# A five-part decoder of attentions and feed-forwards: expert outputs scaled by ACT and summed by POOL, and rotary queries packed into full 128-row blocks

## The chip, the cores and the metric

The kernel runs on one core of one Trainium2 chip. The metric is the time of one execution in microseconds (us), the median of several runs. The engines are called PE (TensorE, matmuls), DVE (VectorE), ACT (ScalarE), POOL (GpSimd) and SP (SyncE, which issues most DMAs).

## The reference

The input x is 16 batches of 128 rows of 256 numbers. Four layers follow, each an attention on a shared context and a feed-forward, each with a layer norm ahead of it and added to x. Everything is float32. The change touches two of these eight stages (the first feed-forward and the third attention) and the loading of weights for them.

First feed-forward: for every row t, every output column o has its own router over 8 experts, and the two largest of its 8 logits weigh the two experts' outputs at that column:

```
logits = (h @ router_w.T + router_b).reshape(T, O, E)          # O 256, E 8
w, sel = top_k(softmax(logits), 2); w = w / sum(w)
c[t, sel] += w
expert_out = einsum('th,eoh->teo', h, expert_w) + expert_b
final = einsum('te,teo->to', c, expert_out)
```

Here sel runs over experts for each (t, o), but c has only the axes t and e: the shares of all 256 columns are added up in c[t, e], 8 numbers per row, and these weigh the experts' outputs. Of two logits a and b, the share of a is sigmoid(a - b), which the kernel writes as sigmoid(2 (a - (a + b) / 2)).

Third attention (16 heads): a head's query is x Wq w_kc_q, 192 wide, turned by a rotary table over 192 dimensions (q cos + rotate_half(q) sin), and then multiplied by W_qr and W_kr, which the kernel folds into one 192 x 64 matrix per head. Scores are taken with the turned 64-wide context, then softmax, values from the same context, and a projection.

## The kernel before

All of x stays in SBUF as X, 16 tiles of 128 rows. Each of the eight stages is a function; stages follow one another, separated by barriers on all engines. Within a stage every engine has its own program, written out by hand, and semaphores tie them; the order of the work on each engine is the order of the calls in the code. A float32 matmul appears in the trace as two records of matmul and two of weight load.

**layer0_ffn (L775 and following).** Per tile: PE turns the normalised tile (L839) and then multiplies it by the router weights in four quarters of 512 columns (L846) into banks 0 to 3, each closed by a bias matmul of 3 rows in bf16 (L848, the float32 bias is split into three bf16 parts); then the same with the expert weights into banks 4 to 7. ACT copies the four logits quarters to SBUF (L888; buffers prb and prT in turn). DVE finds the two largest of the 8 logits at each column with a ladder of maximum and minimum operations (L932 to L949) and their mean, "half" (L953). POOL subtracts half from all 2048 logits (L817), ACT takes the sigmoid of all of them in one operation (L895), DVE makes the mask of those that are not below the second largest (L974), POOL multiplies by the mask (L821), and DVE sums over the columns to 8 shares per row (L958). Eight DVE operations then add share times expert output, read from PSUM, to X (L964). DVE does the sums of a tile after the ladder of the next. Of the 16 tiles 12 run in a hardware loop, two tiles per turn.

load_f0 (L618) loads the biases and both weights during the first attention; its last six DMAs on SP (L626) wait for POOL's split of the biases at that stage's end.

**latent_attn and rotary_tiles (L1078, L1333).** latent_attn loads and folds weights for the second and the third attention. For the third: L1121 folds W_qr and W_kr (32 matmuls of 96 columns), L1127 the values with the projection, L1149 the queries (32 matmuls of 192 columns, 16 copies by ACT, L1166). rotary_tiles then goes through 16 tiles. The 192 query dimensions of a head are two halves of 96 (f = 0, 1), and a group g of 8 holds two heads. Per group: queries (L1452: 8 matmuls, weights of 128 x 96) into bank 4 or 5; DVE multiplies the bank by the cosine and by the sine table (L1369, L1370, 96 rows x 512); POOL adds the two (L1346, two operations); rotated (L1462: 4 matmuls with 96 rows and 64 columns, two column halves of the array in turn) gives the turned queries in the 64 dimensions of the keys, in banks 6 and 7; ACT copies them (L1411). Then come scores (L1179), the largest (L518), exponentials (L559), the reciprocal of the sums (L523), shares by POOL (L553), transposes of the probabilities (L1470), values (L1185) and the projection (L1190). The softmax of a tile runs beside the queries of the next.

Of the kernel before, what the change touches and what calls it, by code (L numbers as in the profile page):

```python
# [35 lines left out]
def const_layout():  # L36

    at, off = {}, 0
    for name, n in (("ident", P), ("ones", P), ("group", P), ("below", P), ("causal", P), ("pair", 2),
                    ("cosk", DC), ("sink", DC), ("cosq", 2 * P), ("sinq", 2 * P), ("digits", 4 * DIGITS), ("first", E2)):  # L40
        at[name] = (off, n)
        off += n
# [12 lines left out]
def place_values():  # L55
# [8 lines left out]
    return c  # L64


def const_values():
# [27 lines left out]
    s, k = table(2 * HQ)  # L95
    put("cosq", np.concatenate([k.T[:HQ], k.T[HQ:]], 1), HQ)

    put("sinq", np.concatenate([s.T[HQ:], -s.T[:HQ]], 1), HQ)

# [53 lines left out]
def build(nc, ins, out, xrows, yrows):  # L153
    ctx = ExitStack()
    with ctx:
# [456 lines left out]
        b16 = A.take(2 * N0 // P).rearrange("p (m n) -> p m n", m=2)  # L612
        parts = A.take(3 * N0 // P).bitcast(BF16).rearrange("p (k m n) -> p k m n", k=3, m=2)
        b3 = A.take(N0, 3).bitcast(BF16)
        ones3 = A.take(P // 2, 3).bitcast(BF16)
        AFTER_F0 = A.at
# [12 lines left out]
        def split_bias(pool):  # L629
# [3 lines left out]
            pool.wait_ge(G["b"], 32)  # L633
            for k in range(3):
                st(pool.tensor_copy(parts[:, k, :, :], b16))
                st(pool.tensor_tensor(b16, b16, parts[:, k, :, :], ALU.subtract))
# [138 lines left out]
        def layer0_ffn():  # L775
            S = sems("f0", "bn seen mv var rstd xn xT xnT lg lgs net mid sub exps me mask fin ce eo xo pl")
# [5 lines left out]
            xTs = [xnT[:, :, :], A.take(KC * P).rearrange("p (c s) -> p c s", c=KC)]  # L782
            L = [b[:, :, :].rearrange("p h t -> p (h t)").rearrange("p (e o) -> p e o", e=E0) for b in (prb, prT)]
            A0 = Arena()
            EX = [A0.take(N0).rearrange("p (e o) -> p e o", e=E0) for _ in range(2)]
            MS = A0.take(N0).rearrange("p (e o) -> p e o", e=E0)
# [3 lines left out]
            hi1, mid1, lo1, low1, sm, half = (experts(1)[:, 0, :] for _ in range(6))  # L790
            ce = A.take(E0)
# [1918 lines left out]
```

## Time and profile before

| | us |
|---|---|
| median of 3 runs | 2187.43 (2185.8 to 2188.16) |
| profiled execution | 2184.95 |
| its span, first to last instruction | 2181.5 |
| PE busy | 1846.0 (85%) |
| DVE busy | 1269.7 (58%) |
| POOL busy | 866.6 (40%) |
| ACT busy | 765.0 (35%) |

The busy shares are means over eight stages with different limits, so each stage is looked at in its own window. Windows and times inside a stage are counted from the first instruction. Where two operations of one engine overlap at their ends, what counts in a sum is the pitch, from one start to the next, and not the duration.

### The profile page before, as it was taken

What the parts mean: (1) busy time and instruction counts of PE and PEld (TensorE: products, weight loads), DVE (VectorE), ACT (ScalarE), POOL (GpSimd) and SP (SyncE); (2) the same over time, 40 slices, a digit from 0 to 9 for tenths busy, and PEclk for the clock granted to TensorE, in tenths of its full rate; (3) what the DMA queues carried; (4) which work ended last, traced back from release to release, by engine and by line L of the source; (5) the groups of instructions that cost most, each with busy time, mean ns of one, the idle gap of its engine ahead of it and who ended that gap; (6) DMA issues with size and microseconds to landing.
All of it is one profiled execution on the core that took longest, in us unless ns stands there. A gap on an engine that the chain in (4) does not pass through costs nothing. (4 is left out here: it accounts for less than half of the span.)

```text
span 2181.5 us, 32140 instructions
## 1 busy us (share of the span) xinstructions
PE 1846.0 (85%) x11320; PEld 1243.4 (57%) x11341; DVE 1269.7 (58%) x2611; ACT 765.0 (35%) x2820; POOL 866.6 (40%) x856
## 2 busy tenths in 40 slices
PE   5998989895899995556999999997899979995695
PEld 4663323333777772225888888885555546664472
DVE  5776999995166647991545554443563235555434
ACT  4772221220256643332333333332111125661240
POOL 4663445542064434550555555553000013331345
PEclk8999999996699996556999999997799969996797
DMA  5000000003110000003000000001000000004253
GB/s 223 2 1 1 0 0 0 0 0 95 54 30 2 1 1 1 0 1 135 2 1 2 2 1 2 1 1 60 0 1 0 1 23 2 1 1 169 87 134 123
DMA packets 20743, 63.27 MB, mean 29 GB/s; under 512 B 4701, under 2 KB 13085, under 8 KB 18261
## 3 DMA queue, kind: packets, MB, share of 16 engines
q1 hardware_dynamic: 16228, 49.41, 6.3%
q0 software_dynamic: 4368, 11.93, 2.1%
q8 instruction: 89, 1.46, 0.3%
q14 instruction: 58, 0.47, 0.1%
HBM read 50.95 MB, written 10.35 MB: 28 GB/s over the span
## 5 line engine op out<-in xcount | busy, mean ns | idle before, releaser
L559 ACT ACTIVATE prb<-ps,nmx 128x128 f32<-128x128 f32 x1024 | 361.6, 376 | 97.9 <-DVE nmx L518 97.6
L553 POOL TENSOR_TENSOR prb<-prb,rden 128x512 f32<-128x512 f32 x256 | 265.9, 1039 | 318.3 <-DVE rden L523 318.2
L1346 POOL TENSOR_TENSOR arena<-arena 96x256 f32<-96x256 f32 x256 | 180.7, 725 | 211.7 <-DVE arena L1370 211.0
L559 ACT ACTIVATION_READ_ACCUMULATOR prb<-ps,nmx 128x1 f32 x1024 | 221.4, 216 | 0.0
L527 DVE COPY prT<-ps 128x512 f32<-128x512 f32 x192 | 130.4, 679 | 115.7 <-PE ps L573 114.3
L518 DVE TENSOR_REDUCE nmx<-ps 128x4 f32<-128x512 f32 x256 | 170.9, 679 | 35.3 <-PE ps L1179 34.1
L1369 DVE TENSOR_TENSOR arena<-ps,C 96x512 f32<-96x512 f32 x128 | 87.2, 682 | 162.2 <-PE ps L1452 162.2
L846 PE MATMUL ps<-arena 128*128 128x512 f32 x256 | 133.9, 647 | 27.2 <-DVE X L964 23.3
L573 PE MATMUL ps<-C,prb 128*128 128x128 f32 x768 | 124.0, 285 | 24.0 <-POOL prb L553 13.1
L846 PE MATMUL ps<-arena,xnT 128*128 128x512 f32 x256 | 130.2, 632 | 13.2 <-DVE X L964 9.4
L2068 PE MATMUL ps<-arena 128*128 128x512 f32 x256 | 121.4, 619 | 4.7 <-DVE arena L2205 4.3
L1452 PE MATMUL ps<-xnT,arena 128*96 128x128 f32 x1024 | 121.1, 274 | 0.5 <-ACT xnT L1399 0.5
L1190 PE MATMUL ps<-arena,cT 128*128 128x256 f32 x512 | 121.3, 386 | 0.0
L1452 PE MATMUL ps<-arena 128*96 128x128 f32 x1024 | 121.3, 274 | 0.0
L1452 PEld LDWEIGHTS ps<-arena 128*96 128x96 f32 x1024 | 114.3, 163 | 8.4 <-DVE arena L1370 7.3
L573 PEld LDWEIGHTS ps<-C,prb 128*128 128x128 f32 x768 | 87.2, 144 | 55.4 <-POOL prb L553 35.5
L1452 PEld LDWEIGHTS ps<-xnT,arena 128*96 128x96 f32 x1024 | 113.8, 163 | 7.9 <-DVE arena L1370 5.7
L1190 PEld LDWEIGHTS ps<-arena,cT 128*128 128x128 f32 x512 | 94.5, 192 | 16.1 <-issue 5.0
L821 POOL TENSOR_TENSOR arena<-arena 128x2048 f32<-128x2048 f32 x16 | 73.6, 4601 | 73.4 <-DVE arena L974 73.4
L530 DVE BATCH_NORM_STATS2 ST<-X 128x6 f32<-128x256 f32 x80 | 33.4, 417 | 105.1 <-PEq L1102 94.3
L548 POOL TENSOR_TENSOR RS<-VR,mhalf 128x1 f32<-128x1 f32 x80 | 44.8, 560 | 123.6 <-DVE VR L534 123.5
L2257 POOL MEMSET arena<- 128x1536 f32 x1 | 1.4, 1382 | 226.0 <-POOLq L2641 226.0
(334 smaller groups left out, 3645.9 us busy)
## 6 DMA issues: line engine op xcount, KB each, us to landing
y_rows<-prb SPq DMA_DIRECT2D x47, 128.0 KB, 1.8
arena<-in_ctx_pairs SPq DMA_DIRECT2D x4, 1024.0 KB, 7.9
arena<-in_w3gu SPq DMA_DIRECT2D x1, 4096.0 KB, 13.0
X<-in_x SPq DMA_DIRECT2D x1, 2048.0 KB, 9.3
arena<-in_w0r SPq DMA_DIRECT2D x1, 2048.0 KB, 14.4
arena<-in_w0e SPq DMA_DIRECT2D x1, 2048.0 KB, 19.0
arena<-in_w1o SPq DMA_DIRECT2D x1, 2048.0 KB, 13.0
arena<-in_w1q SPq DMA_DIRECT2D x1, 2048.0 KB, 23.5
```

What stands on the lines that cost most here:

```text
L518: dve.tensor_reduce(nmx[:, heads(b)], four(b), AX.X, ALU.max, negate=True).then_inc(S["mx"], 1)
L527: dve.tensor_copy(prT[:, heads(g % 4), :], four(4)).then_inc(S["prTs"], 1)
L553: pool.tensor_tensor(PR[k % 2][:, heads(b), :], PR[k % 2][:, heads(b), :], cols(rden[:, heads(b)], P), ALU.mult).then_inc(S["nrm"], 1)
L559: t = act.activation(PR[k % 2][:, h, :], ps[:, b, (h % 4) * P:(h % 4 + 1) * P], ACT.Exp, bias=nmx[:, h:h + 1], accum_out=sums[:, h:h + 1])
L573: t = pe.transpose(ps[:, 4, h * P:(h + 1) * P], PR[k % 2][:, 4 * b + h, :], ident)
L821: pool.tensor_tensor(EX[u], EX[u], MS, ALU.mult).then_inc(S["me"], 1)
L846: pe.matmul(ps[:, bank + q, :], xTs[u][:, c, :], w[:, (c * 4 + q) * 512:(c * 4 + q + 1) * 512], start=(c == 0), stop=False)
L1190: t = pe.matmul(ps[:, bank, 0:D], cT[:, c * P:(c + 1) * P], w[:, c * D:(c + 1) * D], start=(c == 0), stop=(c == 7))
L1346: pool.tensor_tensor(qr[:, u, f, :, :], qc[:, u, f, :, :], qs[:, u, 1 - f, :, :], ALU.add).then_inc(S["qs"], 1)
L1369: dve.tensor_tensor(qc[:, u, :, :, :], q, tab("cosq"), ALU.mult)
L1452: t = pe.matmul(ps[0:HQ, 4 + g % 2, (2 * f + k) * P:(2 * f + k + 1) * P], af[:, o:o + HQ], XN[p % 2][:, c, :], start=(c == 0), stop=(c == ...
L2068: t = pe.matmul(ps[:, z + j, :], wt[:, c * 1024 + f:c * 1024 + f + P], x[c], start=(c == 0), stop=(c == KC - 1))
```

## The change

**First feed-forward.** The order over tiles is written out, with a pipeline of up to four tiles; the hardware loop is gone. DVE now subtracts the second largest logit (GAP) and half (MID) from all 2048 logits and combines them as min(1e30 GAP, MID) in two halves: a logit below the second largest becomes hugely negative, so its sigmoid is zero and no mask is multiplied. ACT takes the sigmoid per expert with an accumulator, which gives the 8 shares without a reduction. ACT also multiplies the experts' outputs by the shares on their way from PSUM, eight operations of 256, and POOL adds the eight (1024, 512, 256 elements); DVE adds the sum to X. The expert bias is no longer added by PE to each quarter: the shares are turned by one small matmul (8 rows) and multiplied by the 8 x 256 biases, and DVE adds this from PSUM. Only the router bias is split, so three DMAs at the end of the first attention are left of six. Output banks are 4 to 6 in turn, bank 7 holds the turned rows and the bias results.

**Third attention.** It has its own function. The 16 heads' halves of 96 rows are repacked into 12 full blocks of 128 rows per half: of each four heads, two blocks hold the first 64 dimensions of two heads each, and a third holds the last 32 of all four. A tile has 6 groups of two blocks. Queries are 48 matmuls of 128 x 128 weights instead of 64 of 128 x 96. The second product needs every piece by itself: blocks of 64-row pieces take 4 matmuls (64 rows, 64 columns), blocks of 32-row pieces 8 (32 rows, 64 columns), 64 per tile instead of 32. DVE's and POOL's operations have 128 partitions and 6 groups instead of 96 and 8. The tables (512 KB) come with a DMA of their own in this stage instead of as a part of the constants. The inverses and shares of three blocks now stand together in the second group; the turned rows use bank 3, and the first queries of the next tile stand ahead of the scores.

The second feed-forward's code is the same in both kernels.

```diff
 def load_f0(sp):
-    for m, n in enumerate(("b0r", "b0e")):
-        sp.dma_start(b16[:, m, :], ins[n].rearrange("a (p n) -> (a p) n", p=P)).then_inc(G["b"], 16)
-    for n, t in (("w0r", rw), ("w0e", ew)):
+    sp.dma_start(b16, ins["b0r"].rearrange("a (p n) -> (a p) n", p=P)).then_inc(G["b"], 16)
+    for n, t in (("w0r", rw), ("w0e", ew), ("b0e", be)):
         sp.dma_start(t, ins[n]).then_inc(G["w"], 16)
     sp.wait_ge(G["bs"], 6)
     for k in range(3):
-        for m in range(2):
-            sp.dma_start(b3[k:k + 1, m * N0:(m + 1) * N0].rearrange("a (p n) -> a p n", p=P),
-                         parts[:, k, m, :]).then_inc(G["b3"], 16)
+        sp.dma_start(b3[k:k + 1, :].rearrange("a (p n) -> a p n", p=P), parts[:, k, :]).then_inc(G["b3"], 16)
...
+                pool.wait_ge(S["sc"], 4 * k + 4)
+                t = TS[k % 2]
+                pool.tensor_tensor(t[:, 0:4, :], t[:, 0:4, :], t[:, 4:8, :], ALU.add).then_inc(S["pl"], 1)
+                pool.wait_ge(S["pl"], 2 * k + 1)
+                pool.tensor_tensor(t[:, 0:2, :], t[:, 0:2, :], t[:, 2:4, :], ALU.add).then_inc(S["pl"], 1)
+                pool.wait_ge(S["pl"], 2 * k + 2)
+                pool.tensor_tensor(t[:, 0, :], t[:, 0, :], t[:, 1, :], ALU.add).then_inc(S["sum"], 1)
...
+            def outputs(k, q):
+                n = 4 * k + q
+                if n >= 3:
+                    pe.wait_ge(S["sc"], n - 2)
+                for c in range(KC):
+                    t = pe.matmul(ps[:, 4 + n % 3, :], XT4[:, k % 4, c, :], ew[:, (c * 4 + q) * 512:(c * 4 + q + 1) * 512], start=(c == 0), stop=(c == KC - 1))
+                t.then_inc(S["eo"], 1)
+            def shares(k):
+                pe.wait_ge(S["cs"], k + 1)
+                pe.wait_ge(S["xnT"], min(k + 3, TILES))
+                if k:
+                    pe.wait_ge(S["xp"], k)
+                pe.matmul(ps[0:E0, 7, 0:P], ce[k % 3], ident, start=True, stop=True).then_inc(S["c8"], 1)
+            def biases(k):
+                pe.wait_ge(S["c8s"], k + 1)
+                pe.matmul(ps[:, 7, D:2 * D], c8, be, start=True, stop=True).then_inc(S["bo"], 1)
+            rows(0)
+            for p in range(TILES + 2):
+                j = p - 2
                 for q in range(4):
-                    free(q)
-                    for c in range(KC):
-                        pe.matmul(ps[:, bank + q, :], xTs[u][:, c, :], w[:, (c * 4 + q) * 512:(c * 4 + q + 1) * 512],
-                                  start=(c == 0), stop=False)
-                    t = pe.matmul(ps[:, bank + q, :], ones3, b3[:, m * N0 + q * 512:m * N0 + (q + 1) * 512], start=False, stop=True)
-                    t.then_inc(sig, 1)
-            def logits(i, u):
-                pe.wait_ge(S["xnT"], i + 1)
-                def free(q):
-                    if q and not first(i):
-                        pe.wait_ge(S["lgs"], 4 * i + (q - 3))
-                maps(i, u, rw, 0, 0, free, S["lg"])
-            def outputs(i, u):
-                def free(q):
-                    if not first(i):
-                        pe.wait_ge(S["fin"], E0 * i + (2 * q + 2 - E0))
-                maps(i, u, ew, 1, 4, free, S["eo"])
-            def body(i, u):
-                if not last(i, 1):
-                    logits(i + 1, 1 - u)
-                outputs(i, u)
-                if not last(i, 2):
-                    turn(i + 2)
-            turn(0)
-            logits(0, 0)
-            turn(1)
-            steps(pe, body)
+                    if p < TILES:
+                        logits(p, q)
+                    if j >= 0:
+                        outputs(j, q)
+                    if q == 0 and j >= 0:
+                        shares(j)
+                    if q == 1 and j >= 0:
+                        biases(j)
+                    if q == 3 and p + 1 < TILES:
+                        rows(p + 1)
...
+                for e in (2 * q, 2 * q + 1):
+                    t = act.activation(TS[k % 2][:, e, :], ps[:, 4 + n % 3, (e % 2) * D:(e % 2 + 1) * D], ACT.Copy, scale=ce[k % 3][:, e:e + 1])
+                t.then_inc(S["sc"], 1)
+            def chosen(k):
+                if k >= 3:
+                    act.wait_ge(S["c8"], k - 2)
+                for e in range(E0):
+                    if e % 4 == 0:
+                        act.wait_ge(S["low"], 2 * k + e // 4 + 1)
+                    t = act.activation(GAP[:, e, :], GAP[:, e, :], ACT.Sigmoid, scale=2.0, accum_out=ce[k % 3][:, e:e + 1])
+                t.then_inc(S["cs"], 1)
+            columns(0)
+            for p in range(TILES + 2):
+                j = p - 2
+                for q in range(4):
+                    if p < TILES:
+                        keep(p, q)
+                    if j >= 0:
+                        scaled(j, q)
+                    if q == 0 and j >= 0:
+                        act.wait_ge(S["c8"], j + 1)
+                        act.activation(c8, ps[0:E0, 7, 0:P], ACT.Copy).then_inc(S["c8s"], 1)
+                if p + 1 < TILES:
+                    columns(p + 1)
+                if 1 <= p <= TILES:
+                    chosen(p - 1)
...
+            def choose(k):
+                l = L[k % 2]
+                if k:
+                    dve.wait_ge(S["cs"], k)
+                dve.tensor_tensor(GAP, l, bc(low1, E0), ALU.subtract).then_inc(S["gap"], 1)
+                net.need(12)
+                dve.tensor_tensor(MID, l, bc(half, E0), ALU.subtract).then_inc(S["mid"], 1)
+                dve.wait_ge(S["gap"], k + 1)
+                dve.wait_ge(S["mid"], k + 1)
+                for h in range(2):
+                    r = slice(4 * h, 4 * h + 4)
+                    dve.scalar_tensor_tensor(GAP[:, r, :], GAP[:, r, :], 1.0e30, MID[:, r, :], ALU.mult, ALU.min).then_inc(S["low"], 1)
+            stats_dve(dve, S, 0, 1.0)
+            normal_dve(dve, S, 0)
+            stats_dve(dve, S, 1, 1.0)
+            normal_dve(dve, S, 1)
+            for k in range(TILES + 3):
+                if k >= 3:
+                    added(k - 3)
+                if k < TILES:
+                    two_largest(k)
+                if k + 2 < TILES:
+                    stats_dve(dve, S, k + 2, 1.0)
+                if k < TILES:
+                    choose(k)
+                if k + 2 < TILES:
+                    normal_dve(dve, S, k + 2)
+                if 1 <= k <= TILES:
+                    biased(k - 1)
...
+            pe.wait_ge(S["wr"], 48)
+            for f in range(2):
+                for h in range(H):
+                    i, pp, v = seat(h)
+                    q = wqr[h // 8][:, h % 8, f * HQ:(f + 1) * HQ]
+                    m, r = 2 * i + pp, 64 * pp + 32 * v
+                    pe.matmul(ps[DC * v:DC * v + DC, f, m * DC:(m + 1) * DC], q[:, 0:64], kr[:, h, :], start=True, stop=True)
+                    t = pe.matmul(ps[r:r + 32, 2, (4 * f + i) * DC:(4 * f + i + 1) * DC], q[:, 64:HQ], kr[:, h, :], start=True, stop=True)
+            t.then_inc(S["f"], 1)
...
+    def blocks(g):
+        i = 2 * (g // 3)
+        return (((i, 0), (i, 1)), ((i, 2), (i + 1, 2)), ((i + 1, 0), (i + 1, 1)))[g % 3]
...
             def rotated(p, g):
-                n = G8 * p + g
-                if p and g == 4:
+                n = G6 * p + g
+                if p and g == 0:
                     pe.wait_ge(S["rTs"], 2 * p)
-                for f in range(2):
-                    pe.wait_ge(S["qs"], 2 * n + f + 1)
-                    for k in range(2):
-                        t = pe.matmul(ps[DC * k:DC * k + DC, 6 + g // 4, (g % 4) * P:(g % 4 + 1) * P], dm[:, f, 2 * g + k, :],
-                                      qr[:, g % 2, f, k, :], start=(f == 0), stop=(f == 1))
+                pe.wait_ge(S["qs"], 2 * n + 2)
+                for k in range(2):
+                    i, b = blocks(g)[k]
+                    early = (b == 2) == (i % 2 == 1)
+                    s = slice(i * P, (i + 1) * P)
+                    for f in range(2):
+                        x = qr[:, g % 2, f, k, :]
+                        if b < 2:
+                            for v in range(2):
+                                r = DC * (v if b == 0 else 1 - v)
+                                t = pe.matmul(ps[r:r + DC, 6 + b, s], da[DC * v:DC * v + DC, f, 2 * i + b, :], x[DC * v:DC * v + DC, :], start=(early and f == 0), stop=(not early and f == 1))
+                        else:
+                            for v in range(4):
+                                r = DC * (v % 2 if v < 2 else 3 - v)
+                                t = pe.matmul(ps[r:r + DC, 6 + v // 2, s], db[32 * v:32 * v + 32, f, i, :], x[32 * v:32 * v + 32, :], start=(early and f == 0), stop=(not early and f == 1))
                 t.then_inc(S["r"], 1)
...
+                if p < TILES:
+                    rotated(p, G6 - 2)
+                    rotated(p, G6 - 1)
                 if p:
                     project(p - 1, 1)
+                if p + 1 < TILES:
+                    queries(p + 1, 0)
                 if p < TILES:
-                    rotated(p, G8 - 2)
-                    rotated(p, G8 - 1)
                     scores(p, 0)
```

## Rows read from the trace of the kernel before

**Rows 1.** The windows: busy us and count of each engine, granted clock, DMA share, GB/s.
```profile
187.23:524.85 337.62, 293.03 (x648) 100.41 (x648) 318.57 (x405) 69.94 (x92) 165.14 (x45) 0.96 0.00 0
257.07:278.04 20.97, 18.84 (x44) 6.44 (x43) 19.98 (x26) 4.46 (x6) 10.50 (x4) 1.00 0.00 1
1227.71:1256.79 29.08, 29.08 (x268) 24.58 (x270) 14.29 (x29) 10.72 (x41) 15.69 (x21) 1.00 0.01 2
```

**Rows 2.** The timeline of DVE, one tile of the first feed-forward: start, us, engine, line.
```profile
263.61 0.42 DVE L915 BATCH_NORM_STATS2 st<-X 128x6 f32 x1
...
264.51 4.96 DVE L932 TENSOR_TENSOR arena<-prb 128x1024 f32<-128x1024 f32 x1
269.40 1.21 DVE L933 TENSOR_TENSOR arena<-prb 128x1024 f32<-128x1024 f32 x1
...
274.98 0.29 DVE L953 TENSOR_SCALAR arena<-arena 128x256 f32<-128x256 f32 x1
...
275.51 2.28 DVE L958 TENSOR_REDUCE arena<-arena 128x8 f32<-128x2048 f32 x1
278.04 4.38 DVE L964 SCALAR_TENSOR_TENSOR X<-ps,arena,X 128x256 f32 x8 [0.26 <-DVE arena L958]
282.46 2.29 DVE L974 TENSOR_TENSOR arena<-prb,arena 128x2048 f32<-128x2048 f32 x1
284.67 0.42 DVE L915 BATCH_NORM_STATS2 st<-X 128x6 f32 x1
```

**Rows 3.** The timeline around 494 us: POOL and DVE together.
```profile
493.89 5.29 POOL L821 TENSOR_TENSOR arena<-arena 128x2048 f32<-128x2048 f32 x1 [4.16 <-DVE arena L974]
...
494.74 5.52 DVE L933 TENSOR_TENSOR arena<-prT 128x1024 f32<-128x1024 f32 x1
```

**Rows 4.** The groups by line, second feed-forward, POOL: busy, mean ns, idle before.
```profile
L1566 POOL TENSOR_TENSOR arena<-arena 128x704 f32<-128x704 f32 x16 | 26.7, 1671 | 17.6 <-DVE arena L1550 17.6
...
L1558 POOL TENSOR_TENSOR arena<-arena 128x256 f32<-128x256 f32 x16 | 11.6, 724 | 54.5 <-DVE arena L1550 54.5
```

**Rows 5.** The timeline of ACT in the second attention: two exponentials with accumulator.
```profile
618.09 0.37 ACT L559 ACTIVATE prb<-ps,nmx 128x128 f32<-128x128 f32 x1
...
618.43 0.37 ACT L559 ACTIVATE prb<-ps,nmx 128x128 f32<-128x128 f32 x1
```

**Rows 6.** The timeline of PE, first and third feed-forward.
```profile
250.79 1.98 PE L846 MATMUL ps<-arena,xnT 128*128 128x512 f32 x4
...
253.02 1.98 PE L846 MATMUL ps<-arena,xnT 128*128 128x512 f32 x4
...
1579.27 3.60 PE L2068 MATMUL ps<-arena 128*128 128x512 f32 x8
```

**Rows 7.** The timeline of PE, one tile of the third attention.
```profile
1227.60 1.09 PE L1462 MATMUL ps<-arena 96*64 96x128 f32 x16
1228.63 2.05 PE L1179 MATMUL ps<-KVT,rT 64*128 64x128 f32 x32
1230.61 5.48 PE L1452 MATMUL ps<-arena 128*96 128x128 f32 x48
1236.02 0.66 PE L1462 MATMUL ps<-arena 96*64 96x128 f32 x8
1236.61 0.66 PE L1470 MATMUL ps<-C,prb 128*128 128x128 f32 x4
```

**Rows 8.** The timeline of PE, folding of the third attention's weights.
```profile
1000.24 2.82 PE L1121 MATMUL ps<-kfold,prb 64*96 64x64 f32 x16 [11.16 <-DMA kfold<-in_w2kr]
```

**Rows 9.** The timeline at the end of the first attention.
```profile
166.38 3.80 SPq L626 DMA_DIRECT2D arena<-arena  x6
...
168.73 0.42 DVE L544 TENSOR_TENSOR X<-ps,X 128x256 f32<-128x256 f32 x1 [2.41 <-PE ps L605]
172.57 0.43 DVE L915 BATCH_NORM_STATS2 st<-X 128x6 f32<-128x256 f32 x1 [3.41 <-PEq L2641]
```

**Rows 10.** The DMA issues by line: KB each, us from issue to landing.
```profile
C<-in_consts SPq DMA_DIRECT2D x1, 679.0 KB, 4.0
```

More of the change, by code:

```diff
@@ L775, in layer0_ffn @@
         def layer0_ffn():
-            S = sems("f0", "bn seen mv var rstd xn xT xnT lg lgs net mid sub exps me mask fin ce eo xo pl")
+            S = sems("f0", "bn mv var rstd xn xT xnT lg lgs net gap mid low cs eo sc c8 c8s bo pl sum xp xo")
             A = Arena(AFTER_F0)
@@ L789, in layer0_ffn @@
             hi2, mid2, lo2, low2 = experts(2), experts(2), experts(2), experts(2)
-            hi1, mid1, lo1, low1, sm, half = (experts(1)[:, 0, :] for _ in range(6))
-            ce = A.take(E0)
+            hi1, mid1, lo1, low1, both, half = (experts(1)[:, 0, :] for _ in range(6))
+            ce = [A.take(E0) for _ in range(3)]
+            c8 = A.take(P, E0)
             def bc(ap, n):
                 return ap.rearrange("p (a o) -> p a o", a=1).to_broadcast([P, n, D])
-            def steps(eng, body):
-                body(0, 0)
-                body(1, 1)
-                with eng.Fori(0, (TILES - 4) // 2) as k:
-                    for u in range(2):
-                        body(2 * k + (2 + u), u)
-                body(TILES - 2, 0)
-                body(TILES - 1, 1)
             with nc.Block() as block:
@@ L902, in _, with columns, keep @@
-                    columns(0, 0)
-                    for q in range(4):
-                        keep(0, 0, q)
-                    columns(1, 1)
-                    steps(act, body)
+                    def columns(k):
+                        act.wait_ge(S["xT"], k + 1)
+                        act.activation(XT4[:, k % 4, :, :], ps[:, 7, 0:D].rearrange("p (c s) -> p c s", c=KC), ACT.Copy).then_inc(S["xnT"], 1)
+                    def keep(k, q):
+                        act.wait_ge(S["lg"], 4 * k + q + 1)
+                        if k >= 2 and q == 0:
+                            act.wait_ge(S["mid"], k - 1)
+                        act.activation(L[k % 2][:, 2 * q:2 * q + 2, :], ps[:, q, :].rearrange("p (e o) -> p e o", e=2), ACT.Copy).then_inc(S["lgs"], 1)
@@ L947, in two_largest @@
                         j = net.go(dve.tensor_tensor(low1, lo1, mid1, ALU.max))
-                        net.need(max(j, m))
-                        n = net.go(dve.tensor_tensor(sm, low1, hi1, ALU.add))
+                        net.need(j)
+                        n = net.go(dve.tensor_tensor(both, low1, hi1, ALU.add))
                         net.need(n)
-                        if not first(i):
-                            dve.wait_ge(S["sub"], i)
-                        dve.tensor_scalar(half, sm, 0.5, None, ALU.mult).then_inc(S["mid"], 1)
@@ L1491, in scores @@
                                 pe.wait_ge(S["xo"], k)
+                        if a:
+                            pe.wait_ge(S["xnT"], min(k + 2, TILES))
                         latent_scores_pe(pe, k, a).then_inc(S["sc"], 1)
                     rows(0)
+                    queries(0, 0)
                     for p in range(TILES + 1):
-                        for g in range(G8):
+                        for g in range(1, G6):
                             if p < TILES:
```

407 lines of the change are left out of this document (211 added, 196 removed).

## The prediction

> **What bounds the kernel now.** I read the windows first, one for each of the two stages that are touched, then the timeline of one tile in each. The first feed-forward runs from its first comparison at 187.23 us to its last addition at 524.85 us, 337.6 us for 16 tiles. In one tile of it (20.97 us, from the first L964 of a tile to that of the next) DVE is busy 19.98 us and PE 18.84 us, so DVE is the bound and PE is close behind [rows 1]. DVE's order there is: statistics, the two L932/L933 comparisons, a ladder of smaller ones, half and normalise, one reduction (L958), eight L964, the mask L974 [rows 2]. What the reader is to see is that L932 takes 4.96 us where its twin L933 takes 1.21 us on the same shape. The reason stands in a pair of rows of a later tile: there L932 was first, POOL's L821 started while it ran and took 5.29 us, and the L933 behind it took 5.52 us, until 1.1 us after POOL's end [rows 3]. A DVE operation with two SBUF tensors and a POOL tensor operation exclude each other; POOL costs DVE 3.75 us per tile. During L817, the other large POOL operation, DVE reduces or reads PSUM (L958, L964) and loses nothing [rows 2].
>
> A steady tile of the rotary attention takes 29.08 us, with PE busy all of it at full clock (DVE 14.3, ACT 10.7, POOL 15.7 us) [rows 1]. It is PE's, and the question there is only how long PE's list is.
>
> **First feed-forward, DVE's list per tile.** By pitches, start to start [rows 2]: statistics 0.90; L933 and the ladder 5.58 (269.40 to 274.98); L932, without POOL in the way, at L933's 1.21; half and normalise 0.53 (274.98 to 275.51). These stay: 8.2. New: two broadcast subtractions of 2048 (GAP and MID) at L974's pitch of 2.21 (282.46 to 284.67): 4.42, and about 0.15 for their two semaphores. Two scalar_tensor_tensor of 1024: no row of that shape; no less than L933's 1.21 for a plain comparison of it, no more than four L964, 1.9; I take 1.22, since L933 has the same two SBUF inputs, together 2.45. Two additions of 256, one from PSUM: between a quarter of L933, 0.3, and one L964 with its start, 0.55; I take 0.35 each, 0.7. Sum 15.9. Gone: the reduction 2.53, eight L964 4.4, one mask 2.2 (with the 8.2 and POOL's 3.75 they make 21.1, which is the tile of today).
>
> POOL's list: instead of two operations of 2048, most of its 10.50 us per tile [rows 1], come sums of 1024, 512 and 256. Row 256 is 0.724, row 704 is 1.671 [rows 4]: 2.11 ns per element, hence 2.35, 1.26 and 0.72, together 4.3. They start when the last scaled quarter is ready, which is at about the boundary of DVE's iterations, where nothing but two-SBUF operations follow (the addition of the sum, L932, L933, the ladder). So unlike L817 they are not hidden: I charge them at 4.3, less 0.1 each (L933's own 1.21 ended 1.1 after POOL) and 0.2 for the PSUM addition: 3.8. Ends: 0 (all of it beside normalise, statistics and PSUM work) and 4.9 (with the root's 0.55). DVE per tile 15.9 + 3.8 = 19.7 against 20.97.
>
> PE's list: a logits quarter with bias 2.23 (250.79 to 253.02); an output quarter without bias 4 x 0.43 to 0.45 (eight L2068 in 3.60), 1.72 to 1.8 [rows 6]; times four, 15.8. The shares' transpose and the bias matmul with their switches 1.1; turning xn and the wait for ACT's last two scalings and the columns copy, three ACT operations of about 0.4, 1.3. PE 18.2, less than DVE's 19.7. The loop through both (rows need normalised xn, the comparisons need the fourth logits copy, 3 x 3.95 + 2.23, shares and bias 0.9 and a copy of 0.6 = 15.6 us into PE's tile) gives (15.6 + 15.9 + 4 + 1) / 2 = 18.3. ACT: eight sigmoids with accumulator at 0.34 (pitch at 128 elements [rows 5]) and an estimated 0.11 for 128 more elements: 3.6; eight scalings of 256 without accumulator at no more than that, 3.2 to 3.6; the copies, at most the 4.46 it has today [rows 1]; in all under 12 us. Its sigmoids start after the columns copy and are over before PE asks for the shares (3.6 against 3.95). What is queued behind the wait for them is four logits copies, which have 11 us of slack.
>
> Ends of the stage: DVE's first iteration, 15.2 long, frees PE's third tile at 187.2 + 15.2 + 0.9 = 203.3, and the third iteration starts 15.6 later, at 218.9 (DVE itself would be there at 218.7); 13 steps of 19.7 lead to 475.0; the last masks are ready 18.1 later, and then come sigmoids 2.4, scalings with a fourth output quarter at half clock 5.4, sums 4.5, addition 0.5: 506. That is 19 us earlier than 524.85.
>
> **Around it.** The six bias DMAs (3.80 us of issue, ending 170.18) become three; DVE's first instruction of the next stage stands 2.4 behind them at 172.57, but its own last was done at 169.15 [rows 9], so 1.0 is won, not 1.9. The constants shrink from 679 to 423 KB; at 679 KB in 4.0 us [rows 10] that is up to 1.5 us of the first wait, half of it likely: 0.8.
>
> **Rotary attention, PE's list per tile.** In records, two per fp32 matmul [rows 7]: 16 L1462 take 1.03 in one stretch (1227.60 to 1228.63) and 8 take 0.59, so 0.055 per record and 0.15 per stretch; 32 L1179 take 1.98; queries take 48 in 5.41, 0.112 per record. L1462 alternates two column groups and L1179 two row groups: both run two matmuls at once, at half the 0.112. Before: 128 query records 14.7; 64 of L1462 in seven stretches 4.6; the rest (turns, scores, values, project, rows) 9.8. After: 96 query records, 10.7 + six stretches of 0.06 = 11.05; a 128-column weight at the same pitch as a 96-column one, since the moving 128 columns set it. Rotated: 64 records on 64x64 quarters and 64 on 32-row pieces, at 0.055 each 7.1, six stretches 0.9: 8.0. Sum 28.9 to 29.0. The query matmuls saved (3.6) are spent on twice the rotated ones (3.4).
>
> That 0.055 for the 32-row pieces is the choice. Four row groups could run four at once: 0.028. One at a time: 0.107 to 0.112. I take two at once, because each matmul is two records on the same part of the array and the second must follow the first; with starts in order, no more than the tail of one and the head of the next can overlap, as in both rows above. The Trainium skill (TensorE: Matmul & The Clock Gate, "The mechanism") says matmuls start and end in program order, which by these rows' pitch gives the same 8.0. The skill (TensorEngine Tiling (Array Packing), "Key Properties") also says that a change of tiling mode drains the engine; the rows show 0.15 per stretch, and with six stretches for seven it changes nothing.
>
> DVE has six turns for eight, POOL 12 additions for 16; both fall. Following one tile by pitches, every rotated group finds its POOL result at least 2 us early, also behind the inverses that now stand in a row (DVE waits there until 5.6 us into the tile for the fourth exponential). So PE stays the bound: 0.1 per tile less, 1.6 in all. Against that the fold: 32 L1121 matmuls (64 records at 0.16 to 0.18, half clock [rows 8]) become 64 smaller ones; 128 records at 0.08 to 0.107 are 10 to 14 us for 10.4: +2, ends -1 and +4. The added 512 KB table lies behind the other weights and beside this. Together +0.4.
>
> **The sum.** -19 - 1.0 - 0.8 + 0.4 = -20.4. The profiled execution took 2184.95 (span 2181.5 and 3.45 around it), 2.5 below the median of 2187.43; it would come to 2164.6, the median to **2167**.
>
> **Rivals.**
> Four at once: the 32-row pieces at 0.028 save 1.76 per tile, 28 us: 2139; half of that, 2153. For it: four different row groups, two banks. Against: nothing here shows more than two at once. The Trainium skill (TensorE: Matmul & The Clock Gate, "Measured speedup vs the span model") gives 3.07 times for four row pieces, by which it would lie near the first figure.
> POOL's sums hidden: DVE at 15.9, then the 18.3 of the loop bounds; 12 to 13 tiles x 1.4 = 18 us more, 2149. Against: L932's 4.96 us.
> Small matmuls one at a time (slower): if the 32-row pieces, with four row groups, two column groups and two banks in turn, do not overlap, they cost 0.107: 64 x 0.052 = 3.3 per tile, 53 in all, 2220. It decides where the piece's record exceeds 0.055 + 20.4 / (16 x 64) = 0.075. For it: no row has this shape; against: both groupings that are there overlap [rows 7].
> Gain eaten in the first feed-forward: sums, root and added waits cost DVE the full 5.1 it saves, by POOL getting in between at every gap: 2186.
>
> **Chances.** Forecast 0.58 (its own range 2157 to 2177), four at once 0.17, hidden sums 0.08, gain eaten 0.10, one at a time 0.07. A measurement of this kernel can tell about 0.2% (4.4 us) from no change. Faster: the first three, 0.83, less the forecast's thin upper edge: 0.82; same 0.09; slower 0.09. The range 2142 to 2189 leaves out the slow rival and the outer half of the fast ones.
>
> **What would show it.** In the new first feed-forward: a tile of 19.7 us, DVE over 95% busy, L932 or the small comparisons stretched by the lengths of POOL's three sums, PE idle 1 to 2 us at the rows. If the sums are hidden, the tile is 18.3 and PE has no gap. In the rotary loop: a tile of 28.9 with PE full, 32-row records at 0.055 apart; 0.028 or 0.107 decides for a rival. The prediction is wrong if DVE or POOL shows up as what the rotated matmuls wait for, or if ACT's sigmoids delay the shares.

## The result and the profile after

The changed kernel takes 2118.37 us (median of 4 runs, 2115.62 to 2118.68) against 2186.61 (2185.74 to 2188.16) for the kernel before on the same chip: ratio 0.9684, 95% interval 0.9668 to 0.9701. It is 68 us faster; the forecast was 2167, 20 us faster. Direction right, size wrong, and the time lies 24 us below the range.

Windows of the changed kernel: the first feed-forward, one tile of it, the new part of the folding, one rotary tile (columns as in [rows 1]).

```profile
186.26:504.19 317.93, 281.63 (x648) 102.30 (x648) 295.07 (x344) 147.84 (x476) 170.22 (x62) 0.96 0.00 0
335.33:354.36 19.03, 17.80 (x43) 6.45 (x43) 18.72 (x23) 9.33 (x31) 12.19 (x4) 1.00 0.00 0
978.67:1002.57 23.90, 23.90 (x129) 14.67 (x129) 0.00 (x0) 0.00 (x0) 0.00 (x0) 0.50 0.64 272
1195.32:1221.00 25.68, 25.68 (x299) 21.67 (x298) 11.86 (x25) 10.50 (x41) 12.94 (x17) 1.00 0.01 2
```

The stage of the first feed-forward fell from 337.62 to 317.93 us, as forecast (19). The rotary tile fell from 29.08 to 25.68 where 28.9 to 29.0 was forecast; PE is full in both. In the two traces the rotary stage, from the last operation of the stage ahead to its own last addition, took 519.9 us before and 476.9 after: 43 of the 65 us by which the spans differ. The folding at its start takes 12 us more and the tile loop 55 us less.

PE's timeline in one rotary tile (start, us, engine, line, form, count), for [rows 7]:

```profile
1199.18 3.84 PE L1536 MATMUL ps<-arena 128*128 128x128 f32 x32
1202.95 0.68 PE L1553 MATMUL ps<-arena 64*64 64x128 f32 x16
1203.56 0.65 PE L1564 MATMUL ps<-C,prb 128*128 128x128 f32 x4
1204.05 1.95 PE L1536 MATMUL ps<-arena 128*128 128x128 f32 x16
1205.93 1.10 PE L1557 MATMUL ps<-arena 32*64 32x128 f32 x32
1206.96 1.09 PE L1564 MATMUL ps<-C,prb 128*128 128x128 f32 x8
```

By pitches, 16 records of the 64x64 pieces (L1553) take 0.61 us and 32 of the 32-row pieces (L1557) 1.03. A tile has four of the first and two of the second: 4.5 us, where the prediction had 8.0. The queries are near the forecast (16 records in 1.88, six times that 11.3, for 11.05). So the miss per tile is in the rotated matmuls: 3.5 us less, of which the queries take 0.2 back.

The folding, PE's timeline, for [rows 8]:

```profile
978.67 0.47 PE L1373 MATMUL ps<-kfold,prb 64*64 64x64 f32 x2 [10.80 <-DMA kfold<-in_w2kr]
979.08 0.42 PE L1374 MATMUL ps<-kfold,prb 64*32 64x64 f32 x2
979.42 0.47 PE L1373 MATMUL ps<-kfold,prb 64*64 64x64 f32 x2
```

A 64 wide and a 32 wide matmul take turns, 0.75 us a pair, 32 pairs: 23.9 us for 10.4 before.

The first feed-forward, DVE and POOL in the tile whose rows [rows 2] has for the kernel before:

```profile
335.33 1.22 DVE L943 TENSOR_TENSOR arena<-prb 128x1024 f32<-128x1024 f32 x1
336.46 1.22 DVE L944 TENSOR_TENSOR arena<-prb 128x1024 f32<-128x1024 f32 x1
...
340.79 2.46 DVE L956 TENSOR_TENSOR arena<-arena 128x256 f32<-128x256 f32 x1
343.28 1.37 DVE L958 TENSOR_TENSOR arena<-arena 128x256 f32<-128x256 f32 x1
344.69 0.83 DVE L960 TENSOR_TENSOR arena<-arena 128x256 f32<-128x256 f32 x1
...
335.42 7.54 POOL L815 TENSOR_TENSOR arena<-arena 128x1024 f32<-128x1024 f32 x1 [5.26 <-ACT arena L898]
343.04 1.34 POOL L817 TENSOR_TENSOR arena<-arena 128x512 f32<-128x512 f32 x1
344.45 0.79 POOL L819 TENSOR_TENSOR arena<-arena 128x256 f32<-128x256 f32 x1
```

Each of POOL's three sums stretches one comparison of 256 elements, whose own length is 0.42 where no sum stands beside it: 2.04 + 0.95 + 0.41 = 3.4 us of hold, where 3.8 was charged. What the reader is to see besides is L815: its record begins at 335.42, but it stretches no DVE operation until L956, that is until DVE, after eight instructions that follow each other without a gap, first stands still for a semaphore.

### The profile page after: what moved, and what is told of

Read it like the earlier page. It is cut to its first block and busy times, and to the rows that moved or that the text cites. A ratio compares the mean times of both kernels' runs of the same rounds, so it can differ in the third digit from the quotient of the medians.

```text
span 2116.9 us, 32936 instructions
## 1 busy us (share of the span) xinstructions
PE 1800.5 (85%) x11917; PEld 1203.8 (57%) x11917; DVE 1205.8 (57%) x2483; ACT 840.1 (40%) x3221; POOL 826.9 (39%) x808
## 5 line engine op out<-in xcount | busy, mean ns | idle before, releaser
L567 ACT ACTIVATION_READ_ACCUMULATOR prb<-ps,nmx 128x1 f32 x1024 | 228.1, 223 | 0.0
L1430 POOL TENSOR_TENSOR arena<-arena 128x256 f32<-128x256 f32 x192 | 135.2, 727 | 183.9 <-DVE arena L1454 183.9
L556 POOL TENSOR_TENSOR RS<-VR,mhalf 128x1 f32<-128x1 f32 x96 | 81.2, 846 | 189.6 <-DVE VR L542 189.5
L841 PE MATMUL ps<-arena 128*128 128x512 f32 x256 | 129.8, 631 | 9.1 <-ACT arena L882 9.1
L849 PE MATMUL ps<-arena 128*128 128x512 f32 x256 | 130.2, 635 | 0.0
L2171 PE MATMUL ps<-arena 128*128 128x512 f32 x256 | 122.2, 622 | 4.7 <-DVE arena L2308 4.3
L1453 DVE TENSOR_TENSOR arena<-ps,arena 128x512 f32<-128x512 f32 x96 | 65.9, 687 | 96.7 <-PE ps L1536 96.7
L538 DVE BATCH_NORM_STATS2 ST<-X 128x6 f32<-128x256 f32 x96 | 40.1, 418 | 119.3 <-PEq L1112 56.2
L1536 PE MATMUL ps<-xnT,arena 128*128 128x128 f32 x768 | 94.9, 280 | 0.5 <-ACT xnT L1482 0.5
L1536 PE MATMUL ps<-arena 128*128 128x128 f32 x768 | 93.2, 276 | 0.0
L1536 PEld LDWEIGHTS ps<-xnT,arena 128*128 128x128 f32 x768 | 91.0, 195 | 2.4 <-ACT xnT L1482 0.7
L1536 PEld LDWEIGHTS ps<-arena 128*128 128x128 f32 x768 | 89.4, 192 | 1.5 <-issue 0.2
L2171 PEld LDWEIGHTS ps<-arena 128*128 128x128 f32 x256 | 50.6, 200 | 57.6 <-issue 50.3
```

The costliest lines, as they stand in the source:

```text
L556: pool.tensor_tensor(RS[:, k:k + 1], VR[:, k:k + 1], mhalf[:, :], ALU.pow).then_inc(S["rstd"], 1)
L567: t = act.activation(PR[k % 2][:, h, :], ps[:, b, (h % 4) * P:(h % 4 + 1) * P], ACT.Exp, bias=nmx[:, h:h + 1], accum_out=sums[:, h:h + 1])
L841: pe.matmul(ps[:, q, :], XT4[:, k % 4, c, :], rw[:, (c * 4 + q) * 512:(c * 4 + q + 1) * 512], start=(c == 0), stop=False)
L849: t = pe.matmul(ps[:, 4 + n % 3, :], XT4[:, k % 4, c, :], ew[:, (c * 4 + q) * 512:(c * 4 + q + 1) * 512], start=(c == 0), stop=(c == KC - 1))
L1430: pool.tensor_tensor(qr[:, u, f, :, :], qc[:, u, f, :, :], qs[:, u, 1 - f, :, :], ALU.add).then_inc(S["qs"], 1)
L1536: t = pe.matmul(ps[:, 4 + g % 2, (2 * f + k) * P:(2 * f + k + 1) * P], af[:, o:o + P], XN[p % 2][:, c, :], start=(c == 0), stop=(c == KC - 1))
```

## The experiments

**Each half alone.** The first kernel has only the new first feed-forward on the kernel before, the second only the rotary attention and the smaller constants.

> The kernel before with the new first feed-forward alone (its biases and sums). By the bookkeeping of stages in the two traces it wins what the stages show: 1.2 at the boundary and 19.7 inside, about 21 us, ratio 0.990 to 0.991. The rival, that stages pass time on to each other (the clock or the weight loads of later stages absorb a part), gives a gain below 17.

> The kernel before with the new rotary attention and the shorter constants alone. Bookkeeping of stages: 43 in the stage, 0.7 at the start, together about 44 us, ratio 0.980; the prediction on record had 0.4 + 0.8 = 1.2 us for the same part, ratio 0.999.

Measured: 2166.12 (ratio 0.9911, 0.9894 to 0.9927) and 2142.18 (0.9805, 0.9786 to 0.9823). The two gains, 18 and 42 us by the medians, make up 60 of the 68 us; the two ratios multiplied give 0.972 for 0.968, which the ends of the intervals just allow. The first half alone came out below the 21 us of its expectation: by its trace 19.2 us are won up to the end of the first feed-forward, and the third feed-forward, which the change does not touch, took 2.8 longer. The rotary part gave 42 us for the 44 of its expectation, where the prediction had 1.2.

**Pitches of matmuls on the array.** Lines of this form were put behind the folding, one for each shape and list of places. A part of the array is the rows by columns that one matmul's weights take; two records are one matmul.

```
for i in range(32): r, c = [(0, 0), (64, 64)][i % 2]; t = pe.matmul(ps[c:c + 64, r // 32, ...], af[r:r + 64, i * P:i * P + 64], X[r:r + 64, 0, 0:128], start=True, stop=True)
```

> The changed kernel with rows of 32 fp32 matmuls each put between the folding and the tile loop of the rotary attention; their results are used by nobody. Each row has one shape and one placement on the array; the pitch per record (two records per matmul) at the full clock is read. Theory one, both halves free: what counts is which part of the array two neighbours share. A 64x64 tile alone on one square keeps 0.107 us per record, neighbours that alternate only rows or only columns take 0.055, neighbours on the diagonal (neither rows nor columns shared) 0.028 to 0.030. Theory two, the small shape is fast by itself: one 64x64 square takes 0.055 alone, and placement halves that once more: 0.028 already when only rows or only columns alternate. For 32x64 tiles theory one says 0.107 on one place, 0.055 with alternating columns alone, 0.03 as the changed kernel places them. The prediction on record said 0.055 as the floor for all of them. For moving blocks of 64 columns (the fold's) both theories halve what streaming sets, unless a fixed price per matmul holds: then the pitch with 64 columns is as with 128. The row that alternates 64 and 32 wide tiles costs above 0.1 per record if the change of width drains the array, and about half of it if it doesn't. The rows add some 80 us in all.

PE's timeline there: L1411 one square, L1412 rows alternate, L1413 columns alternate, L1414 diagonal, L1415 all four squares, L1421 64 rows by 128 columns with rows alternating, L1426 four 32x32 parts on the diagonal, L1427 one square with 64 moving columns, L1431 the two widths in turn, L1432 the 32 wide alone.

```profile
1033.47 7.09 PE L1411 MATMUL ps<-X,arena 64*64 64x128 f32 x63
...
1040.46 3.60 PE L1412 MATMUL ps<-X,arena 64*64 64x128 f32 x62
...
1043.95 3.60 PE L1413 MATMUL ps<-X,arena 64*64 64x128 f32 x62
...
1047.44 3.60 PE L1414 MATMUL ps<-X,arena 64*64 64x128 f32 x62
1050.78 0.33 PE L1415 MATMUL ps<-X,arena 64*64 64x128 f32 x3
1050.88 0.27 PE L1414 MATMUL ps<-X,arena 64*64 64x128 f32 x1
1050.94 1.96 PE L1415 MATMUL ps<-X,arena 64*64 64x128 f32 x61
...
1079.18 3.74 PE L1421 MATMUL ps<-X,arena 64*128 64x128 f32 x63
...
1107.80 1.95 PE L1426 MATMUL ps<-X,arena 32*32 32x128 f32 x64
1109.68 3.88 PE L1427 MATMUL ps<-X,arena 64*64 64x64 f32 x63
...
1122.87 11.81 PE L1431 MATMUL ps<-X,arena 64*64 64x64 f32 x63
...
1134.48 2.01 PE L1432 MATMUL ps<-X,arena 64*32 64x64 f32 x61
```

One square costs 0.107 us per record, two parts 0.055 to 0.060 however they lie to each other (rows, columns or diagonal), four parts 0.029 to 0.032. Neither theory is right as it was written: the shape alone gains nothing, but the diagonal gains nothing over the column either. What counts is the number of disjoint parts in use. In the middle rows, three records of L1415 start from 1050.78 on, ahead of the last one of L1414 at 1050.88, which stands before them in the program: starts of records are not in program order here. Of the two widths (both rows at half clock), the alternation costs 0.18 per record and the 32 wide alone on four parts 0.032. The rows added 121 us to the kernel (2239.3 in one run), not some 80.

The 32-row lines came out at a changing granted clock (the last column but two), by the windows of that stretch (32x64 on one place, the same further on, then four row groups, two column groups, the kernel's places):

```profile
1052.83:1057.00 4.17, 4.17 (x39) 4.17 (x39) 0.00 (x0) 0.00 (x0) 0.00 (x0) 1.00 0.00 0
1057.00:1061.07 4.07, 4.07 (x28) 4.07 (x27) 0.00 (x0) 0.00 (x0) 0.00 (x0) 0.64 0.00 0
1061.07:1064.48 3.41, 3.41 (x66) 3.41 (x66) 0.00 (x0) 0.00 (x0) 0.00 (x0) 0.50 0.02 5
1064.48:1068.22 3.74, 3.74 (x72) 3.74 (x66) 0.00 (x0) 0.00 (x0) 0.00 (x0) 0.93 0.00 0
1068.22:1071.94 3.72, 3.72 (x71) 3.47 (x67) 0.00 (x0) 0.00 (x0) 0.00 (x0) 0.54 0.01 4
```

Four row groups take 0.053 per record at 0.50, so an estimated 0.027 at the full clock; two column groups 0.058 at 0.93; the kernel's places 0.058 at 0.54, an estimated 0.031.

**Order of issue.**

```
-for f in range(2):
-    for v in range(4): matmul(piece v, half f)
+for v in range(4):
+    for f in range(2): matmul(piece v, half f)
```

> The changed kernel; in each block of the rotated matmuls the loop over the two halves f runs inside the loop over the pieces v, so that each piece's two matmuls follow each other on the same part of the array (A A B B C C D D instead of A B C D A B C D). The same 64 matmuls on the same data. Theory one: a matmul is issued in order and holds up the ones behind it while its own part of the array is still taken, so only neighbours on other parts overlap; each pair then costs about 0.21 us alone: the 32-row stretches (now 1.03) come to about 1.9, the 64x64 stretches (0.61) to about 1.0, a tile to 25.7 + 2 x 0.9 + 4 x 0.4 = 29 us, the kernel to about 2118 + 53 = 2171, almost the time that the prediction on record gave. Rival: matmuls wait in a queue of their part and the order of issue does not matter: 2118 as now.

Measured: 2120.11, ratio 0.9713 (0.9697 to 0.973), against the change's 0.9684: 2 us more by the medians, 6 by the ratios. PE's timeline:

```profile
1203.57 0.69 PE L1553 MATMUL ps<-arena 64*64 64x128 f32 x16
1204.19 0.66 PE L1563 MATMUL ps<-C,prb 128*128 128x128 f32 x4
...
1206.56 1.17 PE L1556 MATMUL ps<-arena 32*64 32x128 f32 x32
1207.66 1.09 PE L1563 MATMUL ps<-C,prb 128*128 128x128 f32 x8
```

The 64x64 stretch takes 0.62 as before and the 32-row stretch 1.10 for 1.03. Theory one (1.0 and 1.9, 2171 us) falls: a matmul whose part is busy does not hold up those behind it, at least not within these stretches.

**Places.**

```
-r = DC * (v if b == 0 else 1 - v)          # 64x64: block 1 on the other diagonal
+r = DC * v                                 # both blocks on the same two squares
-db[32 * v:32 * v + 32, ...], x[32 * v:32 * v + 32, :]
+u = 32 * (v % 2); db[u:u + 32, ...], x[u:u + 32, :]
```

> The changed kernel with other places on the array for the rotated matmuls: the 64x64 pieces of block 1 go to the diagonal as those of block 0 do (two squares in use in a stretch, not four), and the 32-row pieces take their operands from two row groups in place of four, still on four different 32x64 parts (two row groups by two column groups). The sums this makes are not those of the attention; number, shape and order of the matmuls are unchanged. Theory one, a matmul waits only for its own part of the array, and a stretch takes 0.214 us for each matmul of its fullest part, and 0.15: 64x64 stretches go from 0.61 to 4 x 0.214 + 0.15 = 1.0, the 32-row stretches stay at 1.03; per tile +1.6, kernel 2118 + 25 = 2143. Rival, row groups are what can run side by side: the 32-row stretches too go to 1.9, the kernel to 2170 to 2175. Second rival, pitch is set by issue and not by place: 2118.

Measured: 2143.94, ratio 0.9812 (0.9796 to 0.9828). PE's timeline:

```profile
1203.99 1.10 PE L1558 MATMUL ps<-arena 32*64 32x128 f32 x32
1205.02 1.09 PE L1553 MATMUL ps<-arena 64*64 64x128 f32 x16
...
1215.51 1.09 PE L1553 MATMUL ps<-arena 64*64 64x128 f32 x16
1216.53 0.66 PE L1565 MATMUL ps<-C,prb 128*128 128x128 f32 x4
```

The 32-row stretch stays at 1.03 on two row groups, the 64x64 stretch goes from 0.61 to 1.02 (1215.51 to 1216.53), the time to 2143.9 where theory one said 2143. Both rivals (2170 to 2175, and 2118) fall. So the rule of its expectation is borne out: 0.214 us for each matmul of the fullest part, plus 0.15 a stretch. It also fits [rows 7]: 8 matmuls on two parts 4 x 0.214 + 0.15 = 1.01 (read: 1.03), 4 of them 0.58 (0.59).

**Folding sorted by width.**

```
-for f, h: matmul(64 wide); matmul(32 wide)
+for f, h: matmul(64 wide)
+for f, h: matmul(32 wide)
```

> The changed kernel; the first 64 matmuls of the folding run sorted, first all 32 that are 64 wide, then all 32 that are 32 wide, instead of in turn. Theory one, the change of width is what is paid for: the 128 records take 12 to 15 us instead of 23.9, the kernel comes to 2107 to 2109. Rival, a fixed price of some 0.19 us per record for a matmul with 64 moving columns at half clock: 23.9 as now, 2118.

Measured: 2104.0, ratio 0.9638 (0.9622 to 0.9655). Windows of the sorted matmuls, and of the rest up to the tile loop:

```profile
979.06:984.60 5.54, 5.54 (x128) 5.18 (x128) 0.00 (x0) 0.00 (x0) 0.00 (x0) 0.50 1.05 447
984.60:1010.11 25.51, 17.70 (x97) 15.01 (x97) 1.18 (x4) 12.22 (x35) 0.55 (x1) 0.86 0.37 156
```

The same 128 records take 5.5 us, not 23.9, and not the 12 to 15 that theory one allowed; 63 changes of width cost 18.4, 0.29 each at this clock. A part of that is overlap that is lost: wholly one after another, at the 0.057 per record of L1427 above (full clock, so an estimated 0.115 here), the 128 would take 14.7, and 9.2 us, 0.15 per change, come on top. The Trainium skill (TensorEngine Tiling (Array Packing), "Key Properties") says that changing the tiling mode drains the engine; by this trace it does. The total gains 14 of the 18, since PE then waits 4.6 us for weights (the expectation below has the times). Loading the output's weights last was tried against that:

> The version with the sorted folding; the weights of the output folding (2.5 MB) are now loaded last and used last, after the 16 steps that fold the queries. Theory: in the sorted version PE waits for weights, from 990.3 to 994.9 us, and these go on arriving until then, so work that needs the last ones should be the shortest: 1 to 3 us less than the sorted version, 2101 to 2103. Rival: the transfers' end is what counts and PE's remainder is the same: within 1 us of the sorted version.

Measured: 2104.08, ratio 0.9643 (0.9623 to 0.9662): no difference that shows; the rival holds.

**POOL's hold on DVE.** First the sums cut to a sixteenth, then the sums moved to DVE (three additions ahead of the final one).

> The changed kernel with POOL's three sums of the first feed-forward cut to 16 of each expert's 256 columns; this leaves out most of that sum, the waits are as they were. Theory one, DVE is held by POOL some 3.4 us per tile: DVE's tile falls to 15.7, and the loop through PE bounds at 17.8 to 18.3 instead of 19.03, so 12 to 19 us less, 2099 to 2106. Rival, DVE's stretched comparisons are something else, or the tile is PE's already: no change, 2116 to 2120.

> The changed kernel with the three sums of the scaled outputs done by DVE itself, ahead of the final addition; POOL has only the root there. DVE pays 1.21 + 0.6 + 0.35 and three waits, some 2.4 us, for the 3.4 it was held: its tile 18.0, PE's loop 17.8 to 18.3: a tile of 18.0 to 18.4, 10 to 16 us less, 2102 to 2108. Rival, the hold is cheaper than the sums (dependent additions with a drain between them cost 3 us and more, and PE's wait for the added bias grows): 2118 or above.

Measured: 2108.45, ratio 0.9639 (0.9611 to 0.9669), and 2104.92, ratio 0.9634 (0.9611 to 0.9657). The first median lies 2 us above its range, the second inside. The DVE line that heads a tile: one tile with the small sums, then two in a row with the sums on DVE.

```profile
334.82 1.23 DVE L943 TENSOR_TENSOR arena<-prb 128x1024 f32<-128x1024 f32 x1 [2.65 <-ACT prb L888]
...
332.42 1.23 DVE L943 TENSOR_TENSOR arena<-prb 128x1024 f32<-128x1024 f32 x1 [0.42 <-ACT prb L881]
...
351.02 1.23 DVE L943 TENSOR_TENSOR arena<-prT 128x1024 f32<-128x1024 f32 x1 [0.42 <-ACT prT L881]
```

The tile is 18.60 us in both kernels, where their expectations had at most 18.3 and 18.4. With the small sums DVE is busy 15.6 us of it and idles 2.65 until ACT's fourth copy, so the loop through PE bounds there, at 18.6 for the 18.3 of the prediction. DVE's own sums fit into that slack: they cost 2.4 (its three additions, start to start) and save 3.4. The shorter tile is half of the gain, some 5 us in the traces. The rest is at the end of the stage: from the last tile's first comparison to the last addition the changed kernel takes 36.7 us, these two 31.5 and 30.0: there POOL's full sums stand in the chain (4.5 us, 499.26 to 503.77) and stretch L975 by 3.0.

**A pause.** DVE waits for its first comparison before the second (`net.need(a)` ahead of L945).

> The changed kernel with one more wait in the first feed-forward: DVE waits for the end of its first comparison (1024 maxima) before it starts the second. Theory one, POOL's pending sum gets in only where DVE pauses on a semaphore: then POOL's sum of 1024 ends 3 to 4 us sooner (its record is near 3 to 4 us and not 7.5), the second comparison is the one that is stretched, to 3 to 3.5 us, and the comparisons further on less; the tile stays within 0.3 of 19.0. Rival, POOL needs DVE's smaller operations, or a number of them, to get in: its record stays at 7.5 and the second comparison at 1.22.

DVE and POOL in that kernel:

```profile
339.36 3.73 POOL L815 TENSOR_TENSOR arena<-arena 128x1024 f32<-128x1024 f32 x1 [4.87 <-ACT arena L898]
343.16 2.14 POOL L817 TENSOR_TENSOR arena<-arena 128x512 f32<-128x512 f32 x1
...
339.65 1.22 DVE L943 TENSOR_TENSOR arena<-prb 128x1024 f32<-128x1024 f32 x1
340.90 3.27 DVE L945 TENSOR_TENSOR arena<-prb 128x1024 f32<-128x1024 f32 x1
344.10 1.75 DVE L947 TENSOR_TENSOR arena<-arena 128x512 f32<-128x512 f32 x1
```

The numbers of theory one came (3.73 for L815, 3.27 for L945): POOL gets in at the new pause, and L945 is the stretched one. But its word "only" is not borne out by the same rows. POOL's next sum (L817) begins at 343.16, while L945 still runs, and stretches L947, which starts at 344.10 without a pause of DVE ahead of it. In [rows 3] too POOL gets in between L932 and L933, which have no wait between them. So a pause lets POOL in, but POOL can get in without one, and what kept L815 out through eight instructions stays open. The bound on the tile missed as well: the tile is 19.42 us (0.39 more), the kernel, timed once, 2130.57.

**Together.**

> The changed kernel with the sorted folding and the sums on DVE together. If they add up: 14 and 11 us, 2093 to 2095, ratio to the kernel before 0.957 to 0.960. If one eats the other: 2104.

> As the run with both, and in the first feed-forward PE turns the next tile's rows, and ACT copies them, before the last output quarter and its two scalings, not after. PE waited 0.98 us per tile for that copy. If that wait is the loop's, the tile falls from 18.6 to about 18.0 (DVE busy 17.8) and the kernel by 6 to 10 us against the run with both, to about 2086. Rival: the wait moves to DVE, which then waits longer for the fourth logits copy: same time.

Measured: 2092.15, ratio 0.958 (0.9558 to 0.9603), and 2085.28, ratio 0.9548 (0.9528 to 0.9569). The gains add up. In the last kernel a tile takes 18.09 us, for 18.60 without the moved rows, and DVE is its bound again, busy 17.69 of a stretch of 18.10; by its medians it is 7 us below the one without the moved rows, though the two intervals overlap. Both are faster than the kernel of the change.

## Why the prediction was right or wrong

- **What bounds each stage:** right. PE is full in the rotary tile, DVE 98% busy in the first feed-forward's.
- **First feed-forward, -19:** the mechanism is right, and -19.7 was measured, but that the sum came so close is in part luck. The tile is 19.03 for 19.7: the hold is 3.4 for 3.8, the two scalar_tensor_tensor 2.28 for 2.45. So the last tile's first comparison starts at 467.5 and not at 475.0. From there to the end of the stage the prediction had 31.0 us (475.0 to 506), and it took 36.7: the last masks came 20.8 us later and not 18.1, for POOL's sums hold DVE there too, and the rest took 15.9 for 12.8. The loop through PE, put at 18.3, measured 18.6 once DVE was relieved. PE idled 0.76 us for the added bias (PE's L832 behind DVE's L932) and 0.47 for ACT's copy of the rows, together within the 1 to 2 foreseen.
- **Boundary -1.0 and constants -0.8:** right; the traces show -1.2 and -0.7.
- **Rotated matmuls at 0.055 per record:** this is the step that failed. It rested on "each matmul is two records on the same part of the array and the second must follow the first; with starts in order, no more than the tail of one and the head of the next can overlap". The first half stands (0.107 per record on one square). The second does not: order of issue hardly matters (2120 for 2171), and the traced starts cross (1050.78 and 1050.88 above). The Trainium skill (TensorE: Matmul & The Clock Gate, "The mechanism") says that starts and ends keep program order; for the starts of these shapes the measurement decides against it. Rows 7 could not tell, for both its groupings have only two parts: 0.055 was two parts, and it was read as a ceiling. What the runs show in its place is that the pitch goes by the number of disjoint parts in use, and these stretches use four. The rotated matmuls take 4.5 us per tile for 8.0, over 16 tiles 56 us less, more than the 49 by which the forecast missed; other terms took some of it back.
- **The rival "four at once"** had the mechanism for the 32-row pieces (it forecast 2139). It left the 64x64 pieces at 0.055; a stretch of them also uses four squares, two for block 0 and the other two for block 1. By the rule, 4 x (1.03 - 0.61) = 1.7 us per tile more than it counted, 27 us, and 2139 - 27 = 2112.
- **Queries, 0.112 per record:** measured 0.117 (16 records in 1.88), 0.2 us more per tile. Why is open: the width of the weights alone does not show it, since 128x128 weights in the kernel of the pitches take 0.113 to 0.115 at the same clock (L1410, L1425).
- **The fold, +2 (ends -1 and +4):** wrong by +10. "128 records at 0.08 to 0.107" took the price of stretches in one mode; here the mode changes at every matmul. The prediction named the drain at a change of mode and weighed it only by the stretches of the tile loop. In the sum, +0.4 for the rotary stage was -43: 56 less by the rotated matmuls, 12 more by the fold instead of 2, and the rest small terms.
- **Small matmuls one at a time, hidden sums, gain eaten:** all three out. The hidden sums' 2149 named a reserve of 18 us; some 11 of it are real, as the version with DVE's sums shows.

The fast side of the range stopped at half of the second most likely case, and no case had both kinds of small matmul at four at once.

## What to carry to other kernels

Count, for each stretch of small fp32 matmuls, how many disjoint parts of the array it uses, and charge 0.214 us per matmul (128 moving columns, full clock) of the fullest part and 0.15 per stretch; spread neighbouring blocks over different diagonals. Do not alternate two tile widths matmul by matmul: sort them (23.9 us against 5.5 here). A POOL sum beside a DVE list of two-operand SBUF operations can cost DVE more than if DVE did the sum itself (3.4 us against 2.4 here).

## What the runs showed of the hardware

- POOL's L815 waited 5.4 us for its turn beside a row of eight DVE instructions, and got it at DVE's first stop on a semaphore; one more stop moved the hold to that place. Other POOL operations got in between two DVE instructions with no stop between them (L817 in the kernel with the pause, L821 in [rows 3]). What decides is open. The Trainium skill (SBUF — State Buffer, "SBUF: two separate sides") says the pair goes for a whole instruction to whichever starts first; by the trace L815 was kept out over several DVE instructions, not one.
- In a row of 32-row matmuls on one place the granted clock fell from 1.00 to 0.50, that is from 2.4 to 1.2 GHz, with PE busy all the time. It rose to the upper level in the next rows (0.93 over the two column groups), fell again (0.54 over the kernel's places) and was back at 1.00 in the 64x128 rows behind. In the kernel's own rotary tile it stays at 1.00. What decides was not tried.
- A change of tile width between 64x64 and 64x32 costs 0.29 us at 1.2 GHz, lost overlap included. Its price at the full clock was not measured by itself: the alternating line in the pitches also ran at the lower clock.
